# 64-expert mixture: gelu factors as the stationary operand, shares applied per 128 tokens

### What is the reference?

```python
def _L1_ffn_ref(x, w1, b1, w2, b2, router_w, router_b):
    E, H, K = (64, 256, 42)                       # DIM = 128
    N = Bb * Tt                                   # 32 * 166 = 5312 tokens
    logits = x @ router_w + router_b
    probs = jax.nn.softmax(logits, axis=-1)
    top_w, top_idx = jax.lax.top_k(probs, K)
    top_w = jax.nn.softmax(top_w, axis=-1)
    xt = x.reshape(N, C)
    comb = jnp.zeros((N, E), x.dtype).at[jnp.arange(N)[:, None], top_idx].set(top_w)
    h = jax.nn.gelu(jnp.einsum('td,edh->teh', xt, w1) + b1, approximate=False)
    y = jnp.einsum('teh,ehd->ted', h, w2) + b2
    out = jnp.einsum('ted,te->td', y, comb)

h = _L0_tok_ref(x, ...)                           # tokens, then four layers, each added to h
h = h + _L0_attn_ref(_layernorm(h), ...)          # linear recurrence
h = h + _L0_ffn_ref(_layernorm(h), ...)           # 16-expert mixture
h = h + _L1_attn_ref(_layernorm(h), ...)          # sparse attention
h = h + _L1_ffn_ref(_layernorm(h), ...)           # 64-expert mixture
```

### What does the change do?

The down product is turned round. The f16 gelu factors become the stationary operand, 128 tokens at a time, and the 128x128 down weights the moving one, so that the output has tokens on partitions: 7 token tiles x 2 halves x 2 parts = 28 matmuls of 128 columns take the place of 8 matmuls of 448 columns. Gelu results are no longer multiplied by shares. Instead VectorE adds share times output into an accumulator in SBUF, with the share as a per-partition scalar: 7 operations of 128x128 in each step, in two sets (4 tiles and 3 tiles, one PSUM bank each). The shares do not go through HBM. The bias product is made ahead of the steps, for all tokens, and starts the accumulator. Behind the last group the accumulator is transposed back on TensorE and added to the residual, one block at a time. ScalarE writes the gelu of half 1 to SBUF; half 0's factors have four buffers. VectorE's stream is no longer a loop: all 384 steps are written out.

```diff
...
-        cat = sb("cat", [128, 2, PT, E1])
+        shares = sb("shares", [128, NTW, E1])
         red = sb("red", [128, 2, 6, PT])
         best = sb("best", [128, PT, 8])
-        comb = sb("comb", [E1, TP])
-        share = sb("share", [128, DEEPX, WB])
-        hs = k.hc[:, 0:2 * WB].rearrange("p (x n) -> p x n", x=2)
-        factors = k.hc[:, 2 * WB:6 * WB].bitcast(F16).rearrange("p (m x c n) -> p m x c n", m=2, x=2, c=2)
-        h_first, h_second = factors[:, 0], factors[:, 1]
+        comb = sb("comb", [E1, 2, 2 * CW])
+        acc = k.hc
+        hidden = sb("hidden", [128, 2, WB])
+        h0 = sb("h0", [128, KEEP, 2, WB], F16)
+        h1 = sb("h1", [128, 2, 2, WB], F16)
...
-        banks1, banks_y = k.bank[:, 4:6, 0:HW], k.bank[:, 6:8, 0:HW]
+        banks1 = k.bank[:, 4:6, 0:HW]
+        y = [k.bank[:, 6 + q, 0:(end - start) * TW] for q, (start, end) in enumerate(PARTS_Y)]
...
+            for grp in range(1, NG):
+                weights(grp)
+            for tb in range(NWB):
+                store(tb)
             sp.wait_ge(stored, 16 * NWB)
...
                     it = 2 * i + x
-                    pool.wait_ge(scaled[1], it + 1 + DEEPX)
-                    pool.wait_ge(used[1], it + 1)
+                    pool.wait_ge(gelu[1], it + 1)
+                    pool.wait_ge(y_ready[1], it - 1 + KEEP)
                     pool.sem_inc(passed_pool, 1)
-                    g.tensor_scalar(h_first[:, x, 1], hs[:, x], 1.0 - SHARE, 1.0, ALU.mult, ALU.mult).then_inc(first_of[1], 1)
+                    g.tensor_scalar(h1[:, x, 0], hidden[:, x], 1.0 - SHARE, 1.0, ALU.mult, ALU.mult).then_inc(first_of[1], 1)
                     pool.wait_ge(first_of[1], it + 1)
-                    g.tensor_tensor(h_second[:, x, 1], hs[:, x], h_first[:, x, 1], ALU.subtract).then_inc(second_of[1], 1)
+                    g.tensor_tensor(h1[:, x, 1], hidden[:, x], h1[:, x, 0], ALU.subtract).then_inc(second_of[1], 1)
...
+            def biases(p):
+                act.wait_ge(bias_ready, p + 1)
+                sc.activation(two(acc[:, 2 * p * CW:2 * (p + 1) * CW]), k.bank[:, 6:8, 0:CW], ACT.Copy).then_inc(acc_ready, 1)
...
             def expert(grp, tb, e, x):
                 it = number(grp, tb, e)
-                for c, bank in enumerate((banks0(x), banks1)):
-                    act.wait_ge(up[c], it + 1)
-                    sc.activation(bank, bank, ACT.Gelu, bias=b1[:, bass.ds(grp * GE + e, 1), c]).then_inc(gelu[c], 1)
-                act.wait_ge(scaled[0], it + 1)
-                act.wait_ge(used[0], it + 1)
-                sc.activation(two(h_first[:, x, 0]), banks0(x), ACT.Copy, scale=1.0 - SHARE).then_inc(first_of[0], 1)
+                act.wait_ge(up[0], it + 1)
+                sc.activation(banks0(x), banks0(x), ACT.Gelu, bias=b1[:, bass.ds(grp * GE + e, 1), 0]).then_inc(gelu[0], 1)
+                act.wait_ge(up[1], it + 1)
+                act.wait_ge(second_of[1], it + 1)
+                sc.activation(two(hidden[:, x % 2]), banks1, ACT.Gelu, bias=b1[:, bass.ds(grp * GE + e, 1), 1]).then_inc(gelu[1], 1)
+                act.wait_ge(gelu[0], it + 1)
+                act.wait_ge(y_ready[1], it + 1)
+                sc.activation(two(h0[:, x, 0]), banks0(x), ACT.Copy, scale=1.0 - SHARE).then_inc(first_of[0], 1)
...
+            def second(it):
+                if it < 0:
+                    return
+                x = it % KEEP
                 dve.wait_ge(first_of[0], it + 1)
-                v.tensor_tensor(two(h_second[:, y, 0]), banks0(x), two(h_first[:, y, 0]), ALU.subtract).then_inc(second_of[0], 1)
-            def add(nth, tb):
-                dve.wait_ge(used[1], (nth + 1) * GE + 2)
-                v.scalar_tensor_tensor(two(k.h[:, tokens(tb)]), banks_y, 1.0 / LIFT, two(k.h[:, tokens(tb)]), ALU.mult,
-                                       ALU.add).then_inc(y_added, 1)
-            def block_of_tokens(grp, tb, y_of):
-                for x in range(DEEPX):
-                    expert(grp, tb, 0, x, y_of if x == 1 else None)
-                with dve.Fori(1, GE // DEEPX) as quad:
-                    for x in range(DEEPX):
-                        expert(grp, tb, quad, x)
-            for grp in range(NG):
-                block_of_tokens(grp, 0, (grp * NWB - 1, NWB - 1) if grp else None)
-                with dve.Fori(1, NWB) as tb:
-                    block_of_tokens(grp, tb, (grp * NWB + tb - 1, tb - 1))
-            add(NG * NWB - 1, NWB - 1)
+                v.tensor_tensor(two(h0[:, x, 1]), banks0(it), two(h0[:, x, 0]), ALU.subtract).then_inc(second_of[0], 1)
+            def add(it):
+                if it < 0:
+                    return
+                tb, e = it // GE % NWB, it // (GE * NWB) * GE + it % GE
+                for q, (start, end) in enumerate(PARTS_Y):
+                    dve.wait_ge(y_ready[q], it + 1 + q * KEEP)
+                    if it >= NWB * GE or it % GE:
+                        dve.wait_ge(y_added[q], it - (NWB - 1) * GE + 1 if it % GE == 0 else it + 1)
+                    for n in range(start, end):
+                        m = tb * TB + n
+                        last = v.scalar_tensor_tensor(acc[:, m * TW:(m + 1) * TW], y[q][:, (n - start) * TW:(n - start + 1) * TW],
+                                                      shares[:, m, e:e + 1], acc[:, m * TW:(m + 1) * TW], ALU.mult, ALU.add)
+                    last.then_inc(y_added[q], 1)
+            def residual(tb):
+                dve.wait_ge(sums_turned, tb + 1)
+                for q, (start, end) in enumerate(PARTS_Y):
+                    h = k.h[:, tb * WB + start * TW:tb * WB + end * TW]
+                    last = v.tensor_tensor(h, h, k.bank[:, 4 + q, 0:(end - start) * TW], ALU.add)
+                last.then_inc(h_added, 1)
+            steps = NG * NWB * GE
+            for it in range(steps):
+                second(it - 1)
+                tb = it // GE - (NG - 1) * NWB
+                if tb >= 1 and it % GE == TURN_AT:
+                    residual(tb - 1)
+                add(it - 2)
+            second(steps - 1)
+            add(steps - 2)
+            add(steps - 1)
+            residual(NWB - 1)
...
+            def biases(p):
+                pe.wait_ge(comb_ready, p + 1)
+                if p:
+                    pe.wait_ge(acc_ready, p)
+                for m in range(PT):
+                    last = t.matmul(k.bank[:, 6 + m // 3, m % 3 * TW:(m % 3 + 1) * TW], comb[:, p % 2, m * TW:(m + 1) * TW], b2[:],
+                                    start=True, stop=True)
+                last.then_inc(bias_ready, 1)
...
             def up_of(grp, tb, e, c):
                 it = number(grp, tb, e)
                 if c == 0:
                     pe.wait_ge(second_of[0], it + 1)
-                else:
-                    pe.wait_ge(scaled[1], it + DEEPX)
+                elif not isinstance(it, int) or it:
+                    pe.wait_ge(gelu[1], it)
...
-            def down_of(grp, tb, e, c):
+            def down_of(grp, tb, e, q):
                 it = number(grp, tb, e)
-                at = bass.ds((e * HC + c) * 128, 128)
-                for m, hh in enumerate((h_first, h_second)):
-                    if m == 0:
+                start, end = PARTS_Y[q]
+                pe.wait_ge(y_added[q], it + 1)
+                if q == 0:
+                    for c in range(HC):
                         pe.wait_ge(first_of[c], it + 1)
-                    else:
                         pe.wait_ge(second_of[c], it + 3)
-                    for q in range(2):
-                        last = t.matmul(banks_y[:, q], k.weights[:, grp % 2, 2 + m, at], hh[:, e % 2, c, q * HW:(q + 1) * HW],
-                                        start=(grp > 0 and e == 0 and c == 0 and m == 0), stop=(e == GE - 1 and c == HC - 1 and m == 1))
-                last.then_inc(used[c], 1)
-            def bias(tb):
+                for n in range(start, end):
+                    for c, factors in enumerate((h0[:, e % KEEP], h1[:, e % 2])):
+                        at = bass.ds((e * HC + c) * 128, 128)
+                        for m in range(2):
+                            last = t.matmul(y[q][:, (n - start) * TW:(n - start + 1) * TW], factors[:, m, n * TW:(n + 1) * TW],
+                                            k.weights[:, grp % 2, 2 + m, at], start=(c == 0 and m == 0), stop=(c == 1 and m == 1))
+                last.then_inc(y_ready[q], 1)
+            def sums(tb):
                 for q in range(2):
-                    t.matmul(banks_y[:, q], b2[:], comb[:, bass.ds(tb * WB + q * HW, HW)], start=True, stop=False)
-            def block_of_tokens(grp, tb, before, following):
+                    pe.wait_ge(y_added[q], (NG - 1) * NWB * GE + (tb + 1) * GE + 1)
+                for q, (start, end) in enumerate(PARTS_Y):
+                    for n in range(start, end):
+                        m = tb * TB + n
```

(90 more changed lines are left out.)

57 lines of the change are left out of this document (11 added, 46 removed).

### What did one profiled run look like?

One profiled execution on the slowest core, in us unless ns is written; L12 is line 12 of the kernel. 1 busy time (PEld: TensorE's weight loads), 2 busy tenths in 40 slices (PEclk: granted clock), 3 DMA queues, 4 the chain that ended last, 5 costly groups with the idle time before them and its releaser, 6 DMA issues.

```text
span 2253.1 us, 35345 instructions
## 1 busy us (share of the span) xinstructions
PE 1920.4 (85%) x9464; PEld 1057.5 (47%) x9464; DVE 1785.7 (79%) x2821; ACT 1356.3 (60%) x2002; POOL 1444.3 (64%) x1090
## 2 busy tenths in 40 slices
PE   7999103678986886589999999999999999999998
PEld 5566102456655885334444444444444444444444
DVE  4874602753568774989999999999999999999998
ACT  3113202522432453578888878888878888888887
POOL 2100373007968305368888888888888888888887
PEclk9999656985996897589999999999999999999999
DMA  3512013402324103133444454444454444444443
GB/s 85 161 38 85 21 52 80 78 9 75 128 75 131 56 1 134 51 110 135 138 138 136 137 211 135 135 139 142 142 206 140 139 141 141 141 147 147 147 147 114
DMA packets 122751, 257.24 MB, mean 114 GB/s; under 512 B 40212, under 2 KB 56244, under 8 KB 121012
## 3 DMA queue, kind: packets, MB, share of 16 engines
q1 hardware_dynamic: 119988, 250.78, 35.0%
q0 software_dynamic: 2688, 5.44, 0.8%
HBM read 219.13 MB, written 29.59 MB: 110 GB/s over the span
## 4 chain that ended last, share of the span: by engine, by line
PE 51%; DVE 5%; issue 2%; DMA 1%; POOL 0%; ACT 0%; DVEq 0%; SPq 0%; ACTq 0%; POOLq 0%
PE bank L2172 27%; PE bank L2186 24%; DVE hc L2104 1%; DMA m_share<-expert_shares 1%; DVE hc L2108 1%; DVE bank L2101 1%; DVE m_work L2086 1%; PE bank L2193 0%; DVE m_best L2083 0%; DVE h L2112 0%; DVE m_work L2077 0%; DVE m_ut L792 0%; ACT bank L2024 0%; DVE m_best L2076 0%; PE bank L784 0%
## 5 line engine op out<-in xcount | busy, mean ns | idle before, releaser
L2024 ACT ACTIVATE bank<-bank,m_b 128x896 f32<-128x896 f32 x768 | 753.2, 981 | 197.0 <-PE bank L2172 196.4
L1981 POOL TENSOR_TENSOR hc<-hc 128x896 f16<-128x896 f32 x384 | 725.3, 1889 | 31.9
L2186 PE MATMUL bank<-hc,weights 128*128 128x448 f16 x3072 | 707.2, 353 | 8.3 <-DVE h L2112 7.0
L1979 POOL TENSOR_SCALAR hc<-hc 128x896 f16<-128x896 f32 x384 | 359.8, 937 | 167.9 <-PE bank L2186 129.3
L2104 DVE TENSOR_TENSOR hc<-bank,m_share 128x896 f32<-128x896 f32 x384 | 419.1, 1091 | 48.1 <-ACT bank L2024 4.7
L2172 PE MATMUL bank<-m_u_first,weights 128*128 (+1 forms) x1536 | 422.2, 357 | 24.1 <-DVE hc L2104 11.4
L2186 PEld LDWEIGHTS bank<-hc,weights 128*128 128x128 f16 x3072 | 298.3, 98 | 297.5 <-issue 15.3
L2101 DVE TENSOR_TENSOR bank<-bank,m_share 128x896 f32<-128x896 f32 x384 | 418.7, 1090 | 10.4 <-ACT bank L2024 6.2
L2108 DVE TENSOR_TENSOR hc<-bank,hc 128x896 f16<-128x896 f32 x384 | 415.4, 1082 | 5.4 <-ACT hc L2027 5.4
L2172 PE MATMUL bank<-m_u_second,weights 128*128 (+1 forms) x1536 | 418.1, 354 | 0.0
L2027 ACT ACTIVATE hc<-bank 128x896 f16<-128x896 f32 x384 | 352.0, 917 | 37.8 <-DVE bank L2101 25.7
(11 more groups left out here) (320 smaller groups left out, 2221.4 us busy)
## 6 DMA issues: line engine op xcount, KB each, us to landing
m_share<-expert_shares SPq DMA_DIRECT2D x384, 448.0 KB, 3.6
ew_raw<-e_w_dram SPq DMA_DIRECT2D x32, 512.0 KB, 4.5
expert_factors<-ew_made SPq DMA_DIRECT2D x24, 512.0 KB, 3.0
weights<-expert_factors SPq DMA_DIRECT2D x12, 1024.0 KB, 9.1
expert_slots<-lru_zeros SPq DMA_DIRECT2D x1, 7296.0 KB, 28.5
lru_wst<-w_dram SPq DMA_DIRECT2D x16, 256.0 KB, 2.7
weights<-w_dram SPq DMA_DIRECT2D x1, 4096.0 KB, 12.5
xs<-x_dram SPq DMA_DIRECT2D x4, 996.0 KB, 12.3
```

Of the source, the lines that this page charges most:

```text
L1979: g.tensor_scalar(h_first[:, x, 1], hs[:, x], 1.0 - SHARE, 1.0, ALU.mult, ALU.mult).then_inc(first_of[1], 1)
L1981: g.tensor_tensor(h_second[:, x, 1], hs[:, x], h_first[:, x, 1], ALU.subtract).then_inc(second_of[1], 1)
L2024: sc.activation(bank, bank, ACT.Gelu, bias=b1[:, bass.ds(grp * GE + e, 1), c]).then_inc(gelu[c], 1)
L2186: last = t.matmul(banks_y[:, q], k.weights[:, grp % 2, 2 + m, at], hh[:, e % 2, c, q * HW:(q + 1) * HW], start=(grp > 0 and e == 0 and c = ...
```

### How long did it take before?

| what | value |
|---|---|
| time, median of 3 runs | 2250.52 us (2250.28 to 2256.35) |
| the profiled execution | 2254.79 us, span 2253.1 us |
| the 384 steps, first to last scaling of half 0 by VectorE | 968.8 to 2243.0 us |
| busy over the span | PE 85%, PEld 47%, DVE 79%, ACT 60%, POOL 64% |
| granted TensorE clock, mean over the span | 0.914 of full speed |

### What was expected?

The prediction took TensorE to bound the steps before and after, VectorE just below it after: 384 steps 0.14 us shorter save 54 us, about 5 come back, giving 2201 us, range 2160 to 2380.

### Did it help?

Run time went down by 2.3%.

The kernel after takes 2202.06 us (2198.22 to 2204.37, median of 4), the kernel before in the same runs 2252.45 us. The ratio is 0.9773, 95% interval 0.9754 to 0.9793: 50 us less. The prediction said 2201 us.

The account below looks back on a forecast made before the run.

Parts of the forecast that it names:

- TensorE sets the pace before, by its busy share of 97.75%: 384 steps of the kernel before: TensorE busy 97.75 of 100 us, VectorE 95.97; 16 matmuls a step, 3.29 us.
- The step falls from 3.29 us, an average read from one stretch of 100 us, to 3.15: Steps: 0.14 us less in each of 384, 54 us saved.
- Weight loads hide behind matmuls of 128 columns, 57 ns each: Down product after the change: 28 matmuls with their own loads, loads taken to hide, 1.60 us a step.
- The way to a slower kernel that was named, loads that don't hide: Down product: 98 ns per matmul, step 4.26 us, time near 2620 us; slower given 0.35 in all.
- TensorE needs 3.12 us a step: TensorE after the change: 1.52 us for the up product plus 1.60 for the 28 down matmuls.
- Seven additions take 1.9 us, VectorE 3.0 in all: VectorE after: loses two 1.09 us scalings, keeps the 1.08 split, gains additions of about 0.27 each; just below TensorE.
- Up products no longer wait for share scaling, and block-end additions and bias products leave the steps: Steps: these waits and this work go, within the expected 3.15 us a step; no separate sizes.
- About 5 us given back: Outside the steps: the bias product ahead and the transposes behind cost about 5 us of the 54 saved.

### Why was the prediction right in its sum, and where its reasons were off?

The cause of the 50 us: before, each step of an expert was set by a closed loop over the single pair of PSUM banks of hidden half 1, up product, gelu on ScalarE, scaling on VectorE, 3.23 us round, while TensorE's matmuls need 3.04 us of a step and VectorE's operations 3.01. Moving the shares behind the down product took VectorE out of that loop, and TensorE's order, with a short wait for VectorE's additions in it, became the limit with 3.14 us. Block-end work that had pushed VectorE back, once in each of 24 blocks, went with it. The steps gave about 35 us and the block ends about 26, and 11 were given back ahead of and behind the steps.

- **TensorE sets the pace before, by its busy share of 97.75%.** Off. Busy time there holds the modelled ends of matmuls. Sixteen matmuls start 0.19 us apart, 3.04 us, and the step was 3.23, so TensorE idled almost 0.2 us in each; the up product's weight loads waited 179.1 us over the run for the scaling of half 1. With that scaling left out of the kernel before, the step fell to 3.08 us and the time to 2188.3 us. With an operation that nothing in the loop waits for in its place, VectorE had more work than before (3.15 us against 3.01), and still the step fell to 3.15 us and the time to 2223.24 us against 2255.17. So it was neither TensorE nor VectorE's amount of work, but the order in which three engines hand one pair of banks round. The prediction took TensorE to be full at 3.29 us a step; the idle time that the change could win back came from the loop, which it named only as a wait that would leave.
- **The step falls from 3.29 us, an average read from one stretch of 100 us, to 3.15.** Both too low. Over all 384 steps the averages were 3.34 and 3.18 us, block ends included: 0.16 us less a step and not 0.14, so 62 us and not 54. The undisturbed step went from 3.23 to 3.14.
- **Weight loads hide behind matmuls of 128 columns, 57 ns each.** Right: 12 start 55.5 ns apart, at full granted clock (2.4 GHz). The Trainium skill, "TensorE: Matmul & The Clock Gate", section "Back-to-back issue gap", has about 81 ns for such a stream, and N/2.4 + 2.5 ns for an isolated matmul, by which an estimate for 128 columns is 55.8 ns. This trace agrees with the second and not with the first, and the measurement decides. With the down product of the kernel after made by 8 matmuls again, nothing else changed, it took 2195.25 us, only 7 us less, and the intervals overlap. The way to a slower kernel that was named, loads that don't hide, did not come about.
- **TensorE needs 3.12 us a step.** Near, with two small misses that cancel: its matmuls need 1.52 + 1.55 = 3.07 us, and the step takes 3.14, the difference mostly a wait of the first down matmuls for VectorE's additions to clear the output bank. The prediction had no such wait.
- **Seven additions take 1.9 us, VectorE 3.0 in all.** A little high: they start 0.258 us apart, 1.81 us, and with the split at 1.0 VectorE needs 2.8. The 0.27 us each was taken from three like operations with 0.86 us together, which give 0.29 by division; from start to start, with a last one of 0.344, they are 0.258 apart too.
- **Up products no longer wait for share scaling, and block-end additions and bias products leave the steps.** Right, and both were named; but the sizes were not told apart. The undisturbed steps gave 35 us and the block ends 26. With the block-end additions of three groups and the bias products left out of the kernel before, it took 2228.6 us, 24 less.
- **About 5 us given back.** Too small: 11, of which 9 come ahead of the steps, 6.7 of them the bias products and their copies. The gain was put 8 us too low and the price 6 too low, and the two misses nearly cancelled: that 2201 us is so near to 2202 is luck.
- **The transfers of shares.** The prediction gave them nothing. Without 174 MB of them the kernel before took 2246.74 us, 6 us less, and its undisturbed step stayed at 3.23 us. So they are at most a small part of the gain.

### What carries over to other kernels?

Take an engine's own work in a step from the intervals between starts, not from mean durations: here VectorE's three durations add up to 3.26 us and hid that it needs 3.01. A step longer than every engine's own work points to a loop of handovers: follow one buffer round in the timeline and add up its stations. To shorten it, take a station out of the loop or give the buffer a second copy (not tried here); work that nothing in the loop waits for costs little while its engine has room. Before an operand is moved from PSUM to SBUF to cut such a loop, look at what GpSimd does meanwhile: with half 1's gelu written to SBUF and scaled from there, the kernel before took 2574.57 us, 322 more, where 50 were to be won.

### What was not expected of the hardware?

A VectorE operation with both inputs in SBUF waits for a two-input GpSimd operation that is under way. In the kernel before with the scaling of half 1 made from SBUF, that scaling of 128x896 f32 took 2.20 us; its fastest took 1.09, and with one input in PSUM all 384 took 1.08 to 1.09. In the kernel before with one spare operation of 128x32 a step added, that small operation took 1.31 us (0.18 at its fastest), and the kernel 2603.96 us. GpSimd's own two-input operation kept its 1.88 to 1.89 us. It goes the other way too: with a spare operation of 128x448 f32 from SBUF in the place of the scaling, GpSimd's one-input operation mostly began while the spare one ran, and took 1.11 us where it takes 0.94 in the kernel before.

This agrees with the Trainium skill, "SBUF — State Buffer", section "Who interferes with whom", by which a VectorE instruction with two SBUF inputs contends with a GpSimd instruction that reads SBUF, and the port pair that the two share is "an exclusive lock". The additions of the kernel after have one tensor input in PSUM, and kept 335 to 352 ns throughout.
